# Transposed attention scores as four 32-row matmul tiles, wider fillers and new engine orders in a five-layer attention chain

## The edit

- The transposed scores (`st`) become one step of a job, not four. Each is four matmuls with a contraction of 32 partitions: strip m of the keys and of the spread queries, 512 columns, into bank m. The keys are read as they are, and `kmS` and `kmX` are no longer made.
- The subtraction (`su`) also becomes one step: still 16 matmuls, each with a contraction over the 32 partitions of its strip. The selector `indb` shrinks from 16 to 4 blocks.
- Each exponential reads half of every bank, not two whole banks; the next job's `st` waits for both halves.
- GpSimd makes the spread keys of self attention (`kb`) that VectorE made, in two products of half the width, and its other wide products are cut too.
- Waits that end late are put first, the fillers are 128 columns wide, and WARM asks for 112 of them instead of 51. ScalarE's explicit table steps move; all four orders are new. Four loads are issued in another sequence (second part of `WS` and `gb` ahead of the key masks), and the normalisation of the context is written as scalar_tensor_tensor.

```diff
 WARM = counts("""
-u:m0:0=8 l0:t:0=1 l0:t:1=3 p0:qk:1=2 p0:v:1=5 av:1:1=3 o1:y:1=5 m0:y:0=1 l4:t:1=1 av:5:1=1 o2:y:1=2 u:gb:1=3 av:7:1=2
-o3:y:1=4 s:8:0=3 su:8:0=2 l7:t:0=3 l7:t:1=1 x3:h0e:0=1
+o1:y:1=5 o3:y:1=4 s:8:0=3 su:8=2 s:2:0=3 o4:y:1=3 av:9:1=3 u:m3:0=3 o1:y:0=2 x3:v:1=3 p1:v:1=3 l6:t:0=2 l2:t:1=3
+s:3:1=2 o2:y:1=3 s:2:3=2 s:4:1=2 x3:lg:0=2 av:8:1=3 o2:y:0=1 l1:t:0=4 p2:k:0=1 x3:h4:1=3 p3:v:1=1 tu:5=1 u:lgc:0=1
+tu:7=1 p1:v:0=2 m1:hb:0=1 p2:v:0=2 s:0:0=5 f:w1:0=1 u:m0:0=16 m0:y:1=2 tu:1=3 p3:v:0=5 l5:t:1=1 s:4:0=1 o4:y:0=1
+tu:4=1 u:gb:0=1 s:7:3=1 l7:t:1=2 l2:t:0=1
 """)
...
-                act.wait_ge(st_full, 2 * JOB_TURN[j] + half + 1)
-                nc.scalar.activation(P[s][0:kw, 8 * half:8 * half + 8, :],
-                                     big[0:kw, 2 * half:2 * half + 2, :].rearrange("p g (h q) -> p (g h) q", h=4),
-                                     ACT.Exp, scale=SCALE, **masked).then_inc(st_free, 1)
+                nc.scalar.activation(P[s][0:kw, 8 * half:8 * half + 8, :].rearrange("p (g h) q -> p g (h q)", g=4),
+                                     big[0:kw, :, 2 * half * T:2 * (half + 1) * T], ACT.Exp, scale=SCALE,
+                                     **masked).then_inc(st_free, 1)
...
-            def scores_t(j, m):
+            def scores_t(j):
...
-                i = m // 2
-                for c in range(2):
-                    mm(big[0:kw, m, c * 2 * T:(c + 1) * 2 * T], keys_of(j)[1][:, 2 * (m % 2) + c, :],
-                       qm[:, s, 2 * i:2 * i + 2].rearrange("p h q -> p (h q)"), start=(a > 0 and c == 0), stop=False,
+                if JOB_TURN[j]:
+                    pe.wait_ge(st_free, 2 * JOB_TURN[j])
...
+                for m in range(4):
+                    r = slice(32 * m, 32 * m + 32)
+                    mm(big[0:kw, m, :], keys_of(j)[1][r], qm[r, s].rearrange("p h q -> p (h q)"), start=(a > 0), stop=False,
                        skip_group_check=True)
...
-            def subtract(j, i):
+            def subtract(j):
...
                 for c in range(4):
-                    for m in (2 * i, 2 * i + 1):
-                        h = 4 * (2 * (m % 2) + c // 2) + 2 * i + c % 2
-                        i_ = mm(big[0:kw, m, c * T:(c + 1) * T], indb[:, h, 0:kw], mt[:, s, :], start=False,
-                                stop=(c == 3), skip_group_check=True)
-                i_.then_inc(st_full, 1)
+                    for m in range(4):
+                        r = slice(32 * m, 32 * m + 32)
+                        i = mm(big[0:kw, m, c * T:(c + 1) * T], indb[r, c, 0:kw], mt[r, s, :], start=False,
+                               stop=(c == 3), skip_group_check=True)
+                i.then_inc(st_full, 1)
...
             def keep_warm(n, turn):
-                    mm(score[0:64, turn % NB, :].rearrange("p (h k) -> p h k", h=8), oneb[:, 0:64],
+                    mm(score[:, turn % NB, :].rearrange("p (h k) -> p h k", h=8), oneb[:],
                        oneb[:, 0:64].unsqueeze(1).broadcast_to([128, 8, 64]), start=True, stop=True, skip_group_check=True)
```

More of the change, by code:

```diff
@@ L110, in counts, with last_first, turn_of @@
     return {program(step)[0]: int(n) for step, n in (word.split("=") for word in text.split())}
+def last_first(order, items):
+    return sorted(items, key=order.index, reverse=True)
+def turn_of(order, item, *same):
+    return sum(all(i[n] == item[n] for n in (0, *same)) for i in order[:order.index(item) + 1] if i[0] == item[0])
 def job_of(j):
@@ L125 @@
[L125 to L129, removed]
@@ new lines @@
+su:0 s:1:2 u:ga:1 tu:1 av:0:0 av:0:1 st:1 su:1 o0:y:0 u:m1:0 av:1:0 l1:t:0 av:1:1 p1:q:0 s:2:0 s:2:1 o0:y:1 s:2:3
+s:2:2 st:2 tu:2 l1:t:1 p1:v:0 p1:q:1 su:2 s:3:0 s:3:1 s:3:3 av:2:0 s:3:2 st:3 tu:3 av:2:1 su:3 p1:v:1 o1:y:0 av:3:0
+u:m2:0 av:3:1 l2:t:0 o1:y:1 m0:hb:0 m0:ha:0 l4:t:1 l4:t:0 l2:t:1 m0:y:0 m0:ha:1 m0:hb:1 p2:k:0 m0:y:1 l3:t:0 p2:v:0
+p2:q:0 s:4:1 u:ba:0 l3:t:1 s:4:0 s:4:2 p2:q:1 s:4:3 st:4 s:5:1 tu:4 s:5:0 p2:v:1 su:4 s:5:2 u:m3:0 s:5:3 av:4:0 av:4:1
+tu:5 st:5 su:5 o2:y:0 u:gb:0 av:5:0 av:5:1 p4:k:0 l5:t:0 o2:y:1 p3:qk:0 u:gb:1 p3:v:0 s:6:1 l5:t:1 s:6:2 s:6:0 p3:qk:1
@@ new lines @@
+s:6:3 st:6 p3:v:1 p4:v:0 s:7:0 f:t0:0 tu:6 s:7:1 su:6 s:7:2 p4:v:1 s:7:3 av:6:0 tu:7 av:6:1 st:7 su:7 u:lgc:0 o3:y:0
+av:7:0 av:7:1 l6:t:0 o3:y:1 p4:q:0 s:8:0 f:w0:0 l6:t:1 s:8:3 x3:k:0 p4:q:1 s:8:1 s:8:2 st:8 s:9:2 tu:8 su:8 s:9:1
+s:9:0 f:t1:0 s:9:3 av:8:0 tu:9 av:8:1 st:9 su:9 o4:y:0 u:bb:0 av:9:0 av:9:1 x3:v:0 l7:t:0 o4:y:1 m1:hb:0 m1:ha:0
+l7:t:1 m1:y:0 m1:hb:1 m1:ha:1 f:w1:0 m1:y:1 l8:t:0 x3:v:1 x3:s:0 x3:e:0 u:m4:0 x3:h0:0 x3:h2:0 x3:pt:0 l8:t:1 x3:h4:0
+x3:h6:0 x3:ev:0 x3:s:1 x3:lg:0 x3:h4e:0 x3:h0e:0 x3:h2e:0 x3:pt:1 x3:h6e:0 x3:h4:1 x3:ev:1 x3:h2:1 x3:h0:1 x3:h4e:1
@@ L135 @@
+x3:ee:0 x3:h0e:1 x3:h2e:1 x3:lg:1 x3:h6:1 x3:h6e:1 x3:g:0 x3:e:1 x3:ee:1 x3:g:1
 """)
 DVE_ORDER = program("""
[L138 to L141, removed]
@@ L147 @@
-m1:y:0 l8:stat:0 l8:xn:0 m1:y:1 l8:stat:1 x3:s:0 l8:xn:1 x3:px:0 u:m4:0 x3:pt:0 x3:s:1 x3:px:1 x3:lg:0 x3:pt:1 x3:r2:0
-x3:e:0 x3:y:0 x3:lg:1 x3:r2:1 x3:e:1 x3:y:1
+u:c:0 l0:stat:0 l0:stat:1 l0:xn:0 u:m0:0 l0:xn:1 u:k:0 rope:0 rope:1 qm:1 mx:0:0 mx:0:1 u:ci:0 mx:0:2 mx:0:3 mx:1:1
+qm:0 mx:1:0 tr:0 u:ga:0 mx:1:3 l4:stat:0 mx:1:2 u:ga:1 tr:1 l4:xn:0 nt:0:0 nt:0:1 l4:stat:1 o0:y:0 l1:stat:0 u:m1:0
+l1:xn:0 nt:1:0 u:lp:0 u:kc:0 nt:1:1 qm:2 mx:2:0 o0:y:1 mx:2:1 l1:stat:1 mx:2:3 mx:2:2 l1:xn:1 l4:xn:1 tr:2 mx:3:0 qm:3
@@ new lines @@
+mx:3:1 mx:3:3 mx:3:2 nt:2:0 tr:3 nt:2:1 o1:y:0 l2:stat:0 nt:3:0 u:m2:0 l2:xn:0 nt:3:1 o1:y:1 l2:stat:1 l2:xn:1 m0:y:0
+l3:stat:0 l3:xn:0 m0:y:1 l3:stat:1 qm:4 l3:xn:1 mx:4:1 u:ba:0 mx:4:0 mx:4:2 mx:4:3 qm:5 mx:5:1 tr:4 mx:5:0 mx:5:2
+u:m3:0 mx:5:3 nt:4:0 tr:5 nt:4:1 o2:y:0 l5:stat:0 u:gb:0 nt:5:0 l5:xn:0 nt:5:1 o2:y:1 l5:stat:1 qm:6 u:gb:1 l5:xn:1
+mx:6:1 mx:6:2 mx:6:0 qm:7 mx:6:3 mx:7:0 tr:6 mx:7:1 mx:7:2 mx:7:3 nt:6:0 tr:7 nt:6:1 u:lgc:0 o3:y:0 l6:stat:0 nt:7:0
+l6:xn:0 nt:7:1 o3:y:1 l6:stat:1 qm:8 l6:xn:1 mx:8:0 mx:8:3 mx:8:1 mx:8:2 mx:9:2 tr:8 qm:9 mx:9:1 mx:9:0 mx:9:3 nt:8:0
@@ new lines @@
+p1:v:0 ex:2:0 ex:2:1 ex:3:0 p1:v:1 ex:3:1 l2:t:0 m0:hb:0 m0:ha:0 l4:t:1 l4:t:0 l2:t:1 m0:ha:1 m0:hb:1 p2:k:0 l3:t:0
+p2:v:0 p2:q:0 l3:t:1 p2:q:1 tab:exp p2:v:1 ex:4:0 ex:4:1 ex:5:0 ex:5:1 p4:k:0 l5:t:0 p3:qk:0 p3:v:0 l5:t:1 p3:qk:1
+p3:v:1 p4:v:0 f:t0:0 ex:6:0 p4:v:1 ex:6:1 ex:7:0 ex:7:1 l6:t:0 p4:q:0 f:w0:0 l6:t:1 x3:k:0 p4:q:1 ex:8:0 f:t1:0 ex:8:1
+ex:9:0 ex:9:1 x3:v:0 l7:t:0 m1:hb:0 m1:ha:0 l7:t:1 m1:hb:1 m1:ha:1 f:w1:0 l8:t:0 x3:v:1 tab:gelu x3:s:0 tab:exp l8:t:1
+x3:ev:0 x3:s:1 x3:h0:0 x3:h2:0 x3:h4:0 x3:ev:1 x3:lr:0 x3:h6:0 x3:h0:1 x3:h4:1 x3:h2:1 x3:lr:1 tab:silu x3:g:0 x3:h6:1
@@ L195 @@
     i for i in PE_ORDER if not (in_big_banks(i) or in_score_banks(i) or second_part(i) or i[0] in ("st", "su")))}
-JOB_TURN = {item[1]: n for n, item in enumerate(i for i in PE_ORDER if i[0] == "su" and i[2] == 0)}
+JOB_TURN = {item[1]: n for n, item in enumerate(i for i in PE_ORDER if i[0] == "su")}
 def weights_of(item):
@@ L302, in build @@
         ones_ready = sem("ones_ready")
-        silu_done, const_ready, mask_ready, keys_ready = (sem(n) for n in (
-            "silu_done", "const_ready", "mask_ready", "keys_ready"))
+        silu_done, const_ready, own_ready, mask_ready, keys_ready = (sem(n) for n in (
+            "silu_done", "const_ready", "own_ready", "mask_ready", "keys_ready"))
         vp_zeroed, vp_ready, rows_zeroed, tab0_done, tab_done, lgp_ready = (
@@ L316, in build @@
         lc_bn, lc_var, lc_eps, lc_rstd, lc_xn = (sems(n) for n in ("lc_bn", "lc_var", "lc_eps", "lc_rstd", "lc_xn"))
-        rope_done, q_cast, qm_ready, k_ready, kb_ready, km_ready, kx_ready = (sems(n) for n in (
-            "rope_done", "q_cast", "qm_ready", "k_ready", "kb_ready", "km_ready", "kx_ready"))
+        rope_done, q_cast, qm_ready, k_ready, kb_ready, kx_ready = (sems(n) for n in (
+            "rope_done", "q_cast", "qm_ready", "k_ready", "kb_ready", "kx_ready"))
         sums_out, heads_out, heads_back = (sems(n) for n in ("sums_out", "heads_out", "heads_back"))
@@ L373, in keys_of @@
             if a in SELF:
[L374 to L375 removed]
+                return kbS[:, s], qk[:, s, 1, :]
+            return kbX[:, CROSS.index(a), s], kTX[:, CROSS.index(a), s, :]
         block = ctx.enter_context(nc.Block())
@@ L450, in spread_self @@
                     pool.wait_ge(k_ready[s], 1)
-                k = qk[:, s, 1, :].unsqueeze(1).broadcast_to([128, 4, T])
-                g.tensor_tensor(kmS[:, s], k, cs("sm4", 4).unsqueeze(2).broadcast_to([128, 4, T]),
-                                ALU.mult).then_inc(km_ready[s], 1)
+                k = qk[:, s, 1, :].unsqueeze(1).broadcast_to([128, 2, T])
+                for h in (0, 2):
+                    i = g.tensor_tensor(kbS[:, s, h:h + 2], k, cs("hm4", 4)[:, h:h + 2].unsqueeze(2).broadcast_to([128, 2, T]),
+                                        ALU.mult)
+                i.then_inc(kb_ready[s], 1)
             def spread_cross(a, s):
@@ L457, in spread_cross @@
```

(107 more changed lines are left out.)

80 lines of the change are left out of this document (27 added, 53 removed).

## The computation

```
def mha(q, k, v):                      # 16 heads, d = 8
    B, Nq, C = q.shape
    d = C // H
    qh = q.reshape(B, Nq, H, d)
    kh = k.reshape(B, k.shape[1], H, d)
    vh = v.reshape(B, v.shape[1], H, d)
    scores = jnp.einsum('bqhd,bkhd->bhqk', qh, kh) / jnp.sqrt(d)
    attn = jax.nn.softmax(scores, axis=-1)
    return jnp.einsum('bhqk,bkhd->bqhd', attn, vh).reshape(B, Nq, C)
# around each: x = x + gate * (mha(LN(x)...) @ Wo + b); layers 0 and 1 also mask keys
```

## Baseline

| what | before |
|---|---|
| time, median of 2 runs (lowest to highest) | 163.58 us (162.78 to 164.39) |
| the profiled execution, its own time | 164.29 us |
| its span, slowest core (all cores) | 162.5 us (159.0 to 162.5) |
| TensorE matmul busy | 150.0 us, 92% |
| VectorE, ScalarE, GpSimd busy | 92.1, 59.4, 47.8 us |
| chain that ended last, by engine | PE 71%, DVE 12%, DMA 6%, issue 5% |

### Its profile

One profiled execution on the slowest core, in us unless ns is written; L12 is line 12 of the kernel. 1 busy time (PEld: TensorE's weight loads), 2 busy tenths in 40 slices (PEclk: granted clock), 3 DMA queues, 4 the chain that ended last, 5 costly groups with the idle time before them and its releaser, 6 DMA issues.

```text
span 162.5 us, 3157 instructions; the slowest of 8 cores (159.0 to 162.5 us)
## 1 busy us (share of the span) xinstructions
PE 150.0 (92%) x1147; PEld 101.4 (62%) x1147; DVE 92.1 (57%) x288; ACT 59.4 (37%) x123; POOL 47.8 (29%) x100
## 2 busy tenths in 40 slices
PE   7599989999899999899999999999999988999991
PEld 3365444876464766666675565675565747879990
DVE  1367999464835664375457677377543764434274
ACT  3021400523043465627143215252342655728160
POOL 2813983553100033640208893012100113100000
PEclk9999999999999999999999999999999999985799
DMA  5779996100000000000000000000000000000000
GB/s 115 186 179 317 369 309 213 58 3 4 0 0 0 4 0 0 2 4 0 0 4 0 2 0 4 0 0 4 0 0 0 4 0 0 4 0 0 0 16 18
DMA packets 2928, 7.39 MB, mean 45 GB/s; under 512 B 916, under 2 KB 1889, under 8 KB 2530
## 3 DMA queue, kind: packets, MB, share of 16 engines
q1 hardware_dynamic: 2626, 6.75, 13.7%
q10 hardware_dynamic: 288, 0.46, 1.3%
HBM read 7.07 MB, written 0.13 MB: 44 GB/s over the span
## 4 chain that ended last, share of the span: by engine, by line
PE 71%; DVE 12%; DMA 6%; issue 5%; ACT 2%; SPq 2%; POOL 1%; ACTq 0%; DVEq 0%; POOLq 0%
PE big L1018 20%; PE misc L1052 6%; DMA mcT<-in_mcT 6%; PE big L1038 5%; PE score L990 5%; PE score L1211 4%; PE big L1142 3%; PE misc L928 3%; PE misc L1161 3%; PE big L1118 3%; DVE kbS L778 2%; PE misc L1064 2%; PE misc L1074 2%; PE misc L1167 2%; PE score L928 2%
## 5 line engine op out<-in xcount | busy, mean ns | idle before, releaser
L429 POOL TENSOR_TENSOR rs<-rs,mhalf 128x1 f32<-128x1 f32 (+1 forms) x18 | 10.3, 575 | 68.6 <-DVE rs L731 68.6
L579 ACT ACTIVATE P<-big 128x1024 f32<-128x1024 f32 (+1 forms) x16 | 16.3, 1022 | 37.1 <-PE big L1038 37.0
L785 DVE TENSOR_REDUCE mhl<-score 128x4 bf16<-128x308 f32 (+1 forms) x40 | 21.8, 559 | 12.5 <-PE score L990 12.3
L1018 PE MATMUL big<-qm,kmX 128*77 128x256 f32 x96 | 25.2, 388 | 0.5 <-ACT P L579 0.2
L1211 PE MATMUL score<-oneb 128*64 128x512 bf16 x51 | 17.5, 453 | 0.9 <-POOL oneb L494 0.9
L538 ACT ACTIVATE hT<-misc,tab 128x128 f32<-128x128 f32 x16 | 7.3, 457 | 26.7 <-PE misc L938 21.0
L1018 PE MATMUL big<-qm,kmS 128*128 128x256 f32 x64 | 17.0, 390 | 0.0
L1018 PEld LDWEIGHTS big<-qm,kmX 128*77 128x77 f32 x96 | 12.6, 148 | 6.5 <-issue 1.7
L1018 PEld LDWEIGHTS big<-qm,kmS 128*128 128x128 f32 x64 | 11.5, 190 | 2.6 <-issue 1.4
L1052 PE MATMUL misc<-P,Vp 77*32 77x128 f32 (+1 forms) x320 | 12.9, 279 | 0.0
L797 DVE STREAM_TRANSPOSE avt<-misc 128x128 f32<-128x128 f32 x20 | 6.3, 315 | 11.5 <-PE misc L1052 11.1
(11 more groups left out here) (176 smaller groups left out, 258.3 us busy)
## 6 DMA issues: line engine op xcount, KB each, us to landing
WS<-in_ws SPq DMA_DIRECT2D x1, 1536.0 KB, 14.8
W<-in_w SPq DMA_DIRECT2D x1, 1472.0 KB, 20.2
W<-in_w SPq DMA_DIRECT2D x1, 1152.0 KB, 17.2
W<-in_w SPq DMA_DIRECT2D x1, 768.0 KB, 16.5
W<-in_w ACTq DMA_DIRECT2D x1, 320.0 KB, 6.2
W<-in_w SPq DMA_DIRECT2D x1, 320.0 KB, 6.9
gb<-in_gb SPq DMA_DIRECT2D x1, 320.0 KB, 15.2
xb<-in_xb SPq DMA_DIRECT2D x1, 320.0 KB, 17.5
```

The lines of the kernel that those rows point to most:

```text
L429: g.tensor_tensor(rs[0:t, o, s, 1:2], rs[0:t, o, s, 0:1], mhalf[0:t], ALU.pow).then_inc(rstd[s], 1)
L579: nc.scalar.activation(P[s][0:kw, 8 * half:8 * half + 8, :], big[0:kw, 2 * half:2 * half + 2, :].rearrange("p g (h q) -> p (g h) q", h=4), ...
L785: v.tensor_reduce(mhl[:, s, 32 * g:32 * g + 4], at(item)[:, 0:4 * kw].rearrange("p (h k) -> p h k", h=4), AX, ALU.max).then_inc(free(item), 1)
L1018: mm(big[0:kw, m, c * 2 * T:(c + 1) * 2 * T], keys_of(j)[1][:, 2 * (m % 2) + c, :], qm[:, s, 2 * i:2 * i + 2].rearrange("p h q -> p (h q)" ...
```

## Forecast, written ahead of the run

TensorE was taken to bound the attention layers (71% of the chain of waits). Sum: 163.6 - 28 (tiles) + 4 (fillers) + 8 (latency) = 147.6, said as 147 us, range 138 to 157 us.

## On the chip

New time over old: 0.8165, so faster.

The changed kernel takes 133.79 us (median; 133.21 to 136.15), the kernel before 163.41 us in the same runs. The ratio is 0.8165, with a 95% interval of 0.813 to 0.820: 30 us less, where the prediction had 147 us with a range down to 138. In the experiments where the granted clock fell, the cores and the executions of one kernel differ, and the median over all its executions is given.

What follows compares the result with a forecast made beforehand.

Steps and rivals of the forecast that it cites:

- Do the tiles overlap?: Attention jobs on TensorE: overlapping row tiles cut scores 3.44 to about 1.0 us, subtraction 0.90 to about 0.5; up to 28 us.
- The prediction's price for tiles that do not overlap: Strongest way to slower: scores keep 3.44 us, 15 us of fillers on the chain; about 172 us; slower by over 2%: 0.06.
- What is given back: Behind TensorE in each job, maxima, turn, subtraction, exponentials and the next scores' wait for both exponentials give 8 us back.
- The 4 us for fillers: 61 more fillers on TensorE are 15 us, most in waits that shorter work opens; 4 us put on the chain.
- The start and the last block "nearly as they are": The start (loads, rope) and the last block were expected to stay nearly unchanged; no us given.
- A lower clock "would cost some us, not the gain": A lower granted clock, 0.76 in one stretch before, could spread as TensorE has less real work; no own size or chance.

## Looking back

### Why the prediction was too cautious, point by point

**The main cause.** The row tiles take about 3 us of TensorE's work out of each of ten attention jobs, TensorE bounds the attention layers, and fillers with a new order keep its clock at the upper level meanwhile. With the tiles alone undone and the rest of the change left in place the kernel took 167.95 us in place of 133.79: 34.2 us, 31.5 of them on a core that kept full clock in that run.

**Do the tiles overlap? Right, and a little more than predicted.** The prediction took the overlap from the attended values and put the scores of a job at 1.0 us in place of 3.44 and the subtraction at 0.5 in place of 0.9; on the chain one job shows 0.90 and 0.35 us. That is 3.09 us a job, 31 us in all, where the prediction had 28. With all four tiles in one strip of 32 rows, where none can run beside another, a job's scores took 3.69 us at a clock of 1.00, 0.92 us for each of the four matmuls. The Trainium skill, page "TensorE: Matmul & The Clock Gate", section "The mechanism" of its part on packing, says that tiles of different row groups run at the same time and that a pack lasts about as long as one of its matmuls. The trace agrees: 0.90 us on the chain for the pack against 0.92 us for one. The prediction's price for tiles that do not overlap, about 172 us, is no sum of its own terms: 163.6 us and 15 us of fillers are 178.6 us.

**What is given back: the step that failed.** The prediction put 8 us back on the path for the latency behind TensorE (maxima, turn, exponentials, one set of banks). Net of everything else that went with the tiles, nothing came back. With the tiles undone, at full clock, the four later attention layers took 22.0, 22.1, 25.0 and 21.4 us; with them 16.1, 15.1, 19.0 and 14.6. The differences, 5.9, 7.1, 6.0 and 6.8 us for two jobs, are about the 6.2 us that left TensorE, or more. The latency itself can be seen: VectorE's share of the chain rose from 10% of 162.9 us to 20% of 131.4 us, by about 10 us. By the same shares GpSimd paid for it: it fell from 8% to 2%, also by about 10 us. 4.0 us of these are the zeroed key copies, 1.6 of them in the third attention; the rest are mostly spread keys and zeroings that stand beside them in its list. The prediction's sum has no term for the dropped copies. In the kernel before, GpSimd had 1% of the chain; with the tiles undone it also makes the spread keys of self attention, which VectorE made before. So the 31.5 us are the tiles together with the copies that they make needless, and no run separates the two. The 8 us of latency and the 3 us in the size of the tiles are most of the 13 us between 147 and 133.79 us.

The 4 us for fillers are not refuted. With the tiles undone the four later attention layers took 5.8 us longer than in the kernel before (90.5 against 84.7 us), for 61 more fillers, the new order and GpSimd's extra products together.

**The start and the last block "nearly as they are": wrong.** The first attention ended 8.2 us earlier (27.54 against 35.75 us). 5.7 us of that come back when the tiles are undone (two jobs, and zeroed copies ahead of the second job's spread keys on GpSimd). Key masks were a part of the rest: made ahead of the rope again, they moved the first attention by up to 2.4 us on five cores, and by 8.3 to 9.4 us on three cores that got them late and lost their clock. The last block shortened by 3 us by its clock: the profiled core before ran ten microseconds of it at 0.76. Another core of the same run, at 1.00, took 31.9 us from the fifth attention to the end; after, it is 31.2.

**A lower clock "would cost some us, not the gain": wrong, and the largest misjudgement.** It did not cause the miss, since the changed kernel kept its clock. But this rival had no price, and it was the one that could turn the sign. The tiles alone, put into the kernel before with its old engine orders, took 183.47 us, 20 us slower than before, at a mean clock near 0.76. With the changed kernel's fillers as well, still in the old orders, they took 176.32 us at about 0.88, and the changed kernel without its 96 later fillers took 159.18 us at about 0.79. So the fillers are worth 25 us here although they are 17% of the chain, and it takes the rest of the change, its new orders and loads, as well. With the tiles alone, TensorE of the slowest core was busy for 1.90 us from 20 to 25 us, behind a VectorE that waited for the load of the context, and its clock was 0.51 in the next 5 us. The same page of the Trainium skill, section "What's actually happening", says that the slow level is the default and that activity releases it; the direction agrees with these two runs, 0.76 with the tiles in the old orders and 1.00 in the changed kernel. The changed kernel with all tiles in one strip goes against it, measured by the busy share: 96%, and a clock of 0.73 to 0.77.

**What the new orders are worth.** All of the change but the tiles is about 4 us slower than the kernel before (167.95 against 164.17 us in the same runs), a part of it GpSimd's as said above. Orders and fillers brought nothing by themselves; the tiles need them. Tiles and the rest are thus no sum of two gains: one alone is +20 us, the other about +4 us, both together are -30 us.

**What stays open.** Which of the moved steps hold the clock was not separated: the new lists were taken whole. Nor was the share of GpSimd's zeroed copies in the 31.5 us. Why the clock fell with all tiles in one strip, although TensorE's records cover 96% of the span, no run shows.

### What to carry to other kernels

When work is taken off an engine that bounds a stage, look at what leaves the other engines with it before putting latency back: here VectorE took about 10 us more of the chain and GpSimd as much less, and all of TensorE's saving showed. Price the clock as a rival with numbers of its own: leaner matmuls can leave TensorE at half its clock and cost more than they save, and a filler in a wait is then no cost. Judge such a change whole, since its parts can each be slower.

### What the hardware showed that was not expected

- With all tiles in one strip of 32 rows TensorE's records covered 96% of the span, and the clock was still at 0.73 to 0.77 on average; the kernel before, at 92%, had 0.96 to 1.00. The busy share on the page did not tell which of the two would run at 2.4 GHz.
- Two starts 0.66 us apart can differ by 7 us in price. With the key masks made first, a core that could start on them at 12.54 us had a clock of 1.00 up to 30 us and ended its first attention at 29.95 us. One that started at 13.20 us, with the same share of busy TensorE from 10 to 20 us (6.42 and 6.45 us), had a clock of 0.64 there and of 0.50 from 20 to 30 us, and ended it at 36.95 us.
- A bf16 filler of 512 columns against 64 columns of weights takes 0.24 us, against 128 columns 0.216 us (1.20 and 1.08 us for five). With 112 fillers the narrow form made the kernel 5.3 us slower at the same clock, of which 112 times 0.024 us are 2.7 us. The weight loads were longer too, 109 ns against 98 (medians). The Trainium skill, page "TensorE: Matmul & The Clock Gate", section "Weight-path perf modes — Fast Weight Load (FWL) and DoubleRow", says that a faster weight load applies at 128 weights of a type other than FP32; the direction agrees, and no run here shows the load mode itself.
